# Register-load tables laid out on multiples of 16 words, and VectorE's addition moved to the head of its slot, in a pre-norm attention and mixture-of-experts block

## The diff under test

Each row of `table` now has 144 words. The row of `T_ROW` starts at word 0 of its row, that of `T_EXP` at word 4, that of `T_Y` at word 5, so that the loads of a turn begin at `it * 16` in all three; the three rows are copied from PSUM by three instructions where there was one. TensorE loads 20 values a turn where it loaded 19. `within` and `done` hold only the 27 counts that GpSimd uses, and GpSimd loads them with one instruction. On VectorE the addition into `Y` moves ahead of the multiply `h` in each slot, and the update of the index column stays behind it. A new semaphore, `s_y`, counts additions, and the down product waits for it; `s_acc` is now raised by the index update, and the loads of `XS` and GpSimd wait for it as before.

```diff
@@ -35,11 +35,13 @@
 HALVES = TOKENS // HALF
 AHEAD = 5
 AFTER = AHEAD + TURNS - 1
-LEAD = 5
+WLEAD, YLEAD = 4, 5
+SPAN = 144
 PARTS = 3
 PAD_ROWS = 8
 YROW = D + 2
 T_ROW, T_EXP, T_Y = 0, 1, 2
+LAST = [b for b in range(BLOCKS) if b < 4 or b >= BLOCKS - 4 or (not 16 <= b < 52 and b % 2 == 1) or b % 4 == 3]
 
 
 C_IDENT, C_TRI, C_MASK = 0, P, 2 * P
@@ -161,10 +163,10 @@
         item = sb("item", [P, 3])
         item_b = sb("item_b", [P, 1])
         item_r = sb("item_r", [P, 2])
-        within = sb("within", [P, BLOCKS], BF16)
+        within = sb("within", [P, len(LAST)], BF16)
         table_f = sb("table_f", [P, 3])
-        table = sb("table", [1, 3, LEAD + P], I32)
-        done = sb("done", [1, BLOCKS], I32)
+        table = sb("table", [1, 3, SPAN], I32)
+        done = sb("done", [1, len(LAST)], I32)
 
         XS = sb("XS", [P, BODY, ROW])
         Y = sb("Y", [P, (BLOCKS + 1) * YROW])
@@ -225,7 +227,7 @@
         xs = [sem(f"xs{j}") for j in range(BODY)]
         ysc = [sem(f"ysc{j}") for j in range(4)]
         s_T, s_xhT, s_gu, s_silu, s_h = sem("s_T"), sem("s_xhT"), sem("s_gu"), sem("s_silu"), sem("s_h")
-        s_D, s_acc = sem("s_D"), sem("s_acc")
+        s_D, s_y, s_acc = sem("s_D"), sem("s_y"), sem("s_acc")
         h_gu, h_silu, h_h, h_d, h_add = sem("h_gu"), sem("h_silu"), sem("h_h"), sem("h_d"), sem("h_add")
         yl = [sem(f"yl{q}") for q in range(NQ)]
         c_sum, c_out, s_out = sem("c_sum"), sem("c_out"), sem("s_out")
@@ -291,7 +293,7 @@
                 sp.dma_start(routed[bass.ds(at, P), :], pad[:, 0, :]).then_inc(t_pads, 16)
 
             def rows(it):
-                return values(sp, table[0:1, T_ROW, bass.ds(it * BODY + LEAD, BODY)], EXPERTS * REGION)
+                return values(sp, table[0:1, T_ROW, bass.ds(it * BODY, BODY)], EXPERTS * REGION)
 
             def load(it, at, first):
                 for j in range(BODY):
@@ -330,13 +332,11 @@
                             Z[:, q, t, k, :], None).then_inc(scat[q % 2], 16)
 
 
-            last = [b for b in range(BLOCKS) if b < 4 or b >= BLOCKS - 4 or (not 16 <= b < 52 and b % 2 == 1) or b % 4 == 3]
             pool.wait_ge(t_table, 2)
-            need = [pool.value_load(done[0:1, b:b + 1], min_val=1, max_val=ITEMS) for b in last]
+            need = nc.values_load_multi_w_load_instructions(done[0:1, :], engines=(pool.engine,), min_val=1, max_val=ITEMS)[1]
             for b in range(BLOCKS):
-                if b == 0 or b - 1 in last:
-                    at = next(i for i in range(len(last)) if last[i] >= b)
-                    wait_apart(pool, s_acc, need[at])
+                if b == 0 or b - 1 in LAST:
+                    wait_apart(pool, s_acc, need[sum(a < b for a in LAST)])
                 nc.gpsimd.indirect_dma_start(
                     results, bass.IndirectOffsetOnAxis(ap=Y[:, b * YROW + D:b * YROW + D + 1].bitcast(U32), axis=0),
                     Y[:, b * YROW:b * YROW + D], None).then_inc(ysc[b % 4], 16)
@@ -478,7 +478,7 @@
         def _(dve):
             nc.vector.memset(ones[:, :], 1.0)
             nc.vector.memset(chosen_all[:, :], 0.0)
-            nc.vector.memset(table[0:1, :, 0:LEAD], 0).then_inc(t_table, 1)
+            nc.vector.memset(table[0:1, :, :], 0).then_inc(t_table, 1)
             nc.vector.memset(eps[:, :], LN_EPS)
             nc.vector.memset(pad[:, :, :], 0.0).then_inc(t_pad, 1)
             nc.vector.memset(V[:, :, :, D:D + 1], 1.0).then_inc(s_ones, 1)
@@ -710,13 +710,15 @@
 
             def gather(n, j, y):
 
+                dve.wait_ge(s_D, n + 1)
+                wait(dve, s_y, n)
+                part = Y[:, bass.ds(y, D)]
+                nc.vector.scalar_tensor_tensor(part, pY, XS[:, j, D + 1:D + 2], part, ALU.mult, ALU.add).then_inc(s_y, 1)
+
+            def gather_row(n, j, y):
                 wait(dve, s_acc, n)
                 index = Y[:, D:].bitcast(U32)[:, bass.ds(y, 1)]
-                nc.vector.tensor_tensor(index, XS[:, j, D:D + 1], index, ALU.add)
-                dve.wait_ge(s_D, n + 1)
-                part = Y[:, bass.ds(y, D)]
-                nc.vector.scalar_tensor_tensor(part, pY, XS[:, j, D + 1:D + 2], part,
-                                               ALU.mult, ALU.add).then_inc(s_acc, 1)
+                nc.vector.tensor_tensor(index, XS[:, j, D:D + 1], index, ALU.add).then_inc(s_acc, 1)
 
             def shared_h(i, pair=0):
                 dve.wait_ge(h_silu, i + 1)
@@ -760,15 +762,17 @@
             dve.wait_ge(t_v, 6)
             nc.vector.scalar_tensor_tensor(item_r[:, 1:2], item_b[:, :], float(P), item_r[:, 0:1], ALU.mult, ALU.add).then_inc(t_v, 1)
             nc.vector.tensor_scalar(table_f[:, T_Y:T_Y + 1], item_b[:, :], float(BLOCKS), float(YROW), ALU.min, ALU.mult)
-            nc.vector.tensor_scalar(within[:, :], CN[:, C_BLOCK:C_BLOCK + BLOCKS], item_b[:, :], None, ALU.is_ge)
+            nc.vector.tensor_scalar(within[:, :], CN[:, C_BLOCK:C_BLOCK + len(LAST)], item_b[:, :], None, ALU.is_ge)
             dve.wait_ge(t_v, 7)
             nc.vector.tensor_scalar(table_f[:, T_ROW:T_ROW + 1], item_r[:, 1:2], float(P), float(EXPERTS * REGION),
                                     ALU.add, ALU.min).then_inc(t_tab, 1)
             shared_h(1, 1)
             shared_add(0)
             dve.wait_ge(t_row, 1)
-            nc.vector.tensor_copy(done[0:1, :], pZ[0:1, 64:64 + BLOCKS])
-            nc.vector.tensor_copy(table[0:1, :, LEAD:], pZ[0:1, P:4 * P].rearrange("p (a c) -> p a c", a=3)).then_inc(t_table, 1)
+            nc.vector.tensor_copy(done[0:1, :], pZ[0:1, 64:64 + len(LAST)])
+            for a, lead in ((T_EXP, WLEAD), (T_Y, YLEAD), (T_ROW, 0)):
+                i = nc.vector.tensor_copy(table[0:1, a, lead:lead + P], pZ[0:1, (a + 1) * P:(a + 2) * P])
+            i.then_inc(t_table, 1)
 
             for i in range(1, AHEAD):
                 if i + 1 < AHEAD:
@@ -784,19 +788,22 @@
                         shared_h(it + (AHEAD - 1))
                     if j == 9:
                         shared_add(it + (AHEAD - 1))
+                    if not (first and j < YLEAD):
+                        gather(n - YLEAD, (j - YLEAD) % BODY, y[j])
                     if not (first and j < 2):
                         hidden(n - 2, (j - 2) % BODY)
-                    if not (first and j < LEAD):
-                        gather(n - LEAD, (j - LEAD) % BODY, y[j])
+                    if not (first and j < YLEAD):
+                        gather_row(n - YLEAD, (j - YLEAD) % BODY, y[j])
 
             body(0, True)
             with dve.Fori(1, TURNS) as it:
                 body(it, False)
-            y = values(dve, table[0:1, T_Y, ITEMS:ITEMS + LEAD], BLOCKS * YROW)
-            for k in range(LEAD):
+            y = values(dve, table[0:1, T_Y, ITEMS:ITEMS + YLEAD], BLOCKS * YROW)
+            for k in range(YLEAD):
+                gather(ITEMS - YLEAD + k, BODY - YLEAD + k, y[k])
                 if k < 2:
                     hidden(ITEMS - 2 + k, BODY - 2 + k)
-                gather(ITEMS - LEAD + k, BODY - LEAD + k, y[k])
+                gather_row(ITEMS - YLEAD + k, BODY - YLEAD + k, y[k])
 
 
 
@@ -1035,16 +1042,16 @@
             def down(n, j, w):
 
                 pe.wait_ge(s_xhT, n + 4)
-                wait(pe, s_acc, n)
+                wait(pe, s_y, n)
                 nc.tensor.matmul(pY, xhT[:, (j + 3) % 2, 1, :], WF[:, 2 * EXP_DIM:][:, bass.ds(w, D)],
                                  start=True, stop=True).then_inc(s_D, 1)
 
-            def experts(it, start, count):
-                return values(pe, table[0:1, T_EXP, bass.ds(it * BODY + start, count)], (EXPERTS - 1) * F_EXP)
+            def experts(it, count):
+                return values(pe, table[0:1, T_EXP, bass.ds(it * BODY, count)], (EXPERTS - 1) * F_EXP)
 
             def body(it, first):
 
-                w = experts(it, 1, BODY + 3)
+                w = experts(it, BODY + WLEAD)
                 for j in range(BODY):
                     n = it * BODY + j
 
@@ -1081,7 +1088,7 @@
             pe.wait_ge(t_tab, 1)
             for a in (T_ROW, T_EXP, T_Y):
                 nc.tensor.matmul(pZ[0:1, (a + 1) * P:(a + 2) * P], table_f[:, a:a + 1], ident, start=True, stop=True)
-            nc.tensor.matmul(pZ[0:1, 64:64 + BLOCKS], ones[:, 0:1], within[:, :], start=True, stop=True).then_inc(t_row, 1)
+            nc.tensor.matmul(pZ[0:1, 64:64 + len(LAST)], ones[:, 0:1], within[:, :], start=True, stop=True).then_inc(t_row, 1)
 
 
 
@@ -1093,7 +1100,7 @@
             body(0, True)
             with pe.Fori(1, TURNS) as it:
                 body(it, False)
-            w = experts(TURNS, 1, 4)
+            w = experts(TURNS, WLEAD)
             for k in range(4):
                 if k < 3:
                     transposes(ITEMS + k, 0, k, rows=False)
@@ -1141,7 +1148,7 @@
     consts[0:EXPERTS, C_CUM:C_CUM + EXPERTS] = i[:EXPERTS] <= e
     consts[0:EXPERTS, C_STRICT:C_STRICT + EXPERTS] = i[:EXPERTS] < e
     consts[0:EXPERTS, C_ONE:C_ONE + EXPERTS] = i[:EXPERTS] == e
```

(2 more changed lines are left out.)

## What the kernel has to compute

```python
x = x + attention(_layernorm(x))            # linear attention: 16 heads, elu + 1
xf = _layernorm(x).reshape(N, C)            # N = 4096, C = 128
logits = einsum('nc,ec->ne', xf, router_w)  # 16 experts
top_vals, top_idx = top_k(logits, 2)
gates = sigmoid(top_vals)
gate, up = split(einsum('nc,ech->neh', xf, gate_up_w), 2)
out_all = einsum('neh,ehc->nec', silu(gate) * up, down_w)
moe = einsum('ne,nec->nc', w_full, out_all) # w_full: the gates at the two chosen experts
shared = (silu(xf @ sg.T) * (xf @ su.T)) @ sd.T
x = x + moe + shared
```

## Where the time went without the edit

| | |
|---|---|
| time, median of 3 runs | 301.48 us (299.83 to 303.75) |
| the profiled execution's own time | 301.07 us |
| its span | 299.2 us |
| mean granted clock of TensorE | 0.906 |
| busy: TensorE, VectorE, ScalarE, GpSimd | 81%, 57%, 41%, 41% |
| chain that ended last | PE 55%, DVE 23%, issue 14% |
| expert loop, five turns | about 131 to 262 us |

### Profiler output for the unedited kernel

How to read it: one execution, slowest core, us unless ns; L and a number is a source line. 1 busy time by engine, 2 the same in 40 slices (tenths; PEclk the granted TensorE clock), 3 DMA queues, 4 the chain that set the end, 5 groups by cost and what they waited for, 6 DMA issues and landing times.

```text
span 299.2 us, 5629 instructions
## 1 busy us (share of the span) xinstructions
PE 243.6 (81%) x1315; PEld 180.4 (60%) x1316; DVE 171.8 (57%) x758; ACT 122.3 (41%) x319; POOL 123.0 (41%) x132
## 2 busy tenths in 40 slices
PE   7998999888978889959939993997599489959961
PEld 2566777766765546837528652774466277638951
DVE  4688888889887645414513551453255326532596
ACT  2785756666452131124513550444155235521210
POOL 0000057777777677403432541365155353771000
PEclk9999899999997966978987996999799979987996
DMA  7999941111111114542311331133023221114944
GB/s 247 436 245 187 356 129 47 53 53 53 48 53 58 45 52 124 104 107 74 86 49 43 81 93 43 45 97 88 18 71 89 71 68 38 53 53 132 394 168 168
DMA packets 26775, 33.07 MB, mean 111 GB/s; under 512 B 4465, under 2 KB 20978, under 8 KB 26626
## 3 DMA queue, kind: packets, MB, share of 16 engines
q1 hardware_dynamic: 20050, 21.69, 25.5%
q0 software_dynamic: 4096, 8.46, 8.6%
q10 hardware_dynamic: 2608, 2.68, 2.8%
HBM read 15.74 MB, written 12.75 MB: 95 GB/s over the span
## 4 chain that ended last, share of the span: by engine, by line
PE 55%; DVE 23%; issue 14%; ACT 2%; POOL 2%; DMA 2%; DVEq 1%; POOLq 0%; SPq 0%
PE pKVN L1039 11%; PE pZ L1032 7%; PE pQ L1032 6%; PE pN L847 3%; PE pZ L833 3%; PE pKV L857 3%; DVE ZB L528 3%; PE pKVN L847 2%; PE pZ L929 2%; POOL routed L328 2%; PE pT L1022 2%; DVE c_stat L488 2%; PE pT L833 2%; DVE att L555 2%; PE pKV L936 2%
## 5 line engine op out<-in xcount | busy, mean ns | idle before, releaser
L340 POOL DMA_INDIRECT results<-Y x64 | 61.3, 957 | 85.5 <-DVE Y L718 67.0
L328 POOL DMA_INDIRECT routed<-ZB,ROWS x64 | 61.5, 962 | 61.7 <-DVE ROWS L624 41.5
L1039 PEld LDWEIGHTS pKVN<-WF,xhT 128*128 128x128 f32 x160 | 27.5, 203 | 33.3 <-issue 31.3
L1039 PE MATMUL pKVN<-WF,xhT 128*128 x160 | 38.7, 326 | 7.9 <-DVE Y L718 2.7
L708 DVE TENSOR_TENSOR h<-pQ,sg 128x128 f32<-128x128 f32 x40 | 11.6, 291 | 45.9 <-ACT sg L439 30.0
L434 ACT COPY xhT<-pT 128x256 f32<-128x256 f32 (+1 forms) x42 | 15.2, 362 | 51.4 <-PE pT L1025 47.0
L708 DVE TENSOR_TENSOR h<-pZ,sg 128x128 f32<-128x128 f32 x40 | 11.7, 291 | 33.9 <-ACT sg L439 32.6
L1022 PE MATMUL pT<-CN,XS 128*128 128x128 f32 x40 | 12.2, 304 | 22.9 <-issue 22.9
L718 DVE SCALAR_TENSOR_TENSOR Y<-pKVN,XS,Y 128x128 f32 x80 | 27.9, 349 | 3.0 <-PE pKVN L1039 2.3
L1032 PE MATMUL pZ<-WF,xhT 128*128 x80 | 27.1, 424 | 0.0
L1032 PE MATMUL pQ<-WF,xhT 128*128 x80 | 26.0, 409 | 0.2 <-ACT xhT L434 0.2
(11 more groups left out here) (150 smaller groups left out, 482.3 us busy)
## 6 DMA issues: line engine op xcount, KB each, us to landing
XS<-routed SPq DMA_DIRECT2D x80, 65.0 KB, 1.9
Y<-pad SPq DMA_DIRECT2D x1, 4160.0 KB, 25.3
ZB<-results SPq DMA_DIRECT2D x8, 512.0 KB, 7.0
WF<-w_ffn SPq DMA_DIRECT2D x1, 3456.0 KB, 14.4
routed<-pad SPq DMA_DIRECT2D x33, 65.0 KB, 12.6
X<-x SPq DMA_DIRECT2D x8, 256.0 KB, 5.5
out<-X ACTq DMA_DIRECT2D x8, 256.0 KB, 2.3
routed<-ZB,ROWS POOLq DMA_INDIRECT x64, 2.3
```

What stands on the lines that cost most here:

```text
L328: nc.gpsimd.indirect_dma_start(routed, bass.IndirectOffsetOnAxis(ap=ROWS[:, q, t, k:k + 1], axis=0), Z[:, q, t, k, :], None).then_inc(scat ...
L340: nc.gpsimd.indirect_dma_start(results, bass.IndirectOffsetOnAxis(ap=Y[:, b * YROW + D:b * YROW + D + 1].bitcast(U32), axis=0), Y[:, b * Y ...
L1039: nc.tensor.matmul(pY, xhT[:, (j + 3) % 2, 1, :], WF[:, 2 * EXP_DIM:][:, bass.ds(w, D)], start=True, stop=True).then_inc(s_D, 1)
```

## Expected

The prediction took TensorE's down-product chain and its register-load standstills between turns of the expert loop as the bound: 301.5 - 9 (loads) - 2 (loop head) - 3 (clock) - 3 (addition first), about 284.5 us, range 276 to 292.

## Timing with the edit

Run time went down by 9.0%.

The kernel after takes 276.74 us (median of 10 runs), the kernel before 301.91 us beside it; the ratio is 0.9105, 95% interval 0.9052 to 0.9157, a saving of 27.0 us on 301.9. The ratio is taken from the fast runs of both kernels alone, since the executions of the kernel after spread from 272.9 to 282.1 us; by the medians the saving is 25.2 us. The forecast was 284.5 us, 17 us less than before; the ratio puts the kernel at 274.9 us, under the 276 at which the forecast's range began. The profiled execution of after took 278.73 us, with a span of 276.9 us, so it is one of the longer ones, and two spans compared (299.2 and 276.9) show 22.3 us of the saving.

The account below looks back on a forecast made before the run.

Parts of the forecast that it names:

- That the standstills are TensorE's register load: Between turns of the expert loop TensorE stands still 4.7 to 5.1 us, four times, for its register load.
- those two loads were hidden behind it: At turn boundaries, VectorE's register load, 1.3 us after the change, hides behind TensorE's.
- the price of the short load: TensorE's twenty words take 2.4 us for 4.6; 2.2 us saved at each of four turn boundaries, 9 us.
- The 1.9 us at the loop's head: Ahead of the first turn, TensorE's load ended 1.9 us after the first XS row landed; that wait goes.
- The clock, 3 us: TensorE's slow clock behind long standstills costs some 2 us a turn; half-length standstills spare part, 3 us in all.
- VectorE's addition moved ahead of the multiply, 3 us over 80 slots: In each slot the addition no longer waits for silu: 1.21 us for 1.24, more in shared-work slots, 3 us.
- GpSimd's 27 counts in one load: GpSimd's 27 loads end before its first scatter is due, so nothing is gained.
- The strongest way to a slower end: Five loads each gain 0.25 us; the later multiply holds transposes 0.08 us a slot, 6 us: 309 us; slower 0.02.

## Review

### Why the prediction was right in direction and too small in size

The main cause is TensorE's register load at the head of each turn. With its table row on a multiple of sixteen words it went from 4.59 to 1.44 us (medians), although it loads one word more, and the standstills of TensorE at the four turn boundaries went from 19.4 to 6.7 us. With that one row placed a word further on, and every other part of the change kept, the kernel was back at 300.1 us, 0.996 of the kernel before.

- That the standstills are TensorE's register load, and that an aligned start makes it short: right. With VectorE's and SyncE's loads short and TensorE's long hardly anything was gained (0.996), so those two loads were hidden behind it, as forecast. The aligned table alone, with VectorE's and GpSimd's parts left as before, gave 17.6 of the 27.0 us.
- The step that failed is the price of the short load. The prediction took sixteen words as one burst of 1.25 us and the four behind it at up to 1.1 us, 2.4 us in all. Loads measured by themselves, of GpSimd from a tensor of zeros, show groups of four: 16 words from word 0, 4 or 8 took 1.28, 1.06 and 1.08 us, where a burst of sixteen that wants a multiple of sixteen would have had 4 and 8 as dear as 1 (4.35 us); 4 words from word 0 took 0.32 us and from word 1 0.96 us. TensorE's twenty words took 1.44 us, the standstills shrank by 3.2 us each and not by 2.2: 12.7 us for 9. The sixteen aligned words of `pad_at` could not tell a burst of sixteen from four groups of four, and the prediction settled on the first. The Trainium skill (Runtime: NRT & Kernel Launch, section Instruction fetch mechanics) gives about 200 ns a register, even in bulk, for loads of registers from HBM. These loads read a table in SBUF; here misplaced starts came near that figure (4.59 us for 19 words is 0.24 us a word), and aligned ones did not (1.44 us for 20 is 0.07 us a word).
- The 1.9 us at the loop's head, waited for the load once the first row of `XS` had landed: right, but too small for what it changes. Before, TensorE's first transpose started 1.9 us after the landing; after, it starts on the landing, and with TensorE's row misplaced 2.25 us were waited there again. From that landing to the first addition passed 8.3 us before, 4.7 after and 8.6 with the row misplaced: 3.5 us saved. The 1.6 beyond the wait go with the clock, granted 0.66 from 130 to 140 us before and 0.83 after. The loop's end became 1.7 us shorter (1.1 with the aligned table alone), with five words on VectorE in 0.62 us for 1.22 and four on TensorE in 0.34 for 1.12. The prediction left that out.
- The clock, 3 us: a half-length standstill spares it only at times. In the profiled execution it still fell behind three of four standstills of 1.5 to 1.8 us (granted 0.66 over the next 5 us) and stayed at 1.00 behind one; in another execution of the same work it stayed up behind two. The sum of the four intervals between additions at a boundary was 8.5 us with the fall and 6.8 without, so 1.7 us each time. In size the term was about right: with TensorE's row misplaced the boundaries took 17.2 us more than after, 13.8 of them standstill, which leaves 3.4. What decides it from one boundary to the next stays open. It is a part only of the spread of the kernel's times, 272.9 to 282.1 us: of the 6.3 us between the two executions' spans, 1.6 lie at the boundaries, 3.0 ahead of the first addition and 1.6 behind the last.
- VectorE's addition moved ahead of the multiply, 3 us over 80 slots: the size was right for the order alone (2.8 us, with the table as before), but by luck. The prediction took 0.03 us from every slot, 2.4 us, and plain slots, those without a piece of the shared expert, stay mostly at 1.22 to 1.26 us. The slots that hold a piece of the shared expert fell from about 1.6 to 1.3 us, since the addition no longer stands behind silu; outside the boundaries that is 3.1 us over the loop. With the order alone 1.6 us were lost again at the boundaries (47.7 to 49.3), where the clock fell further. On top of the aligned table the same order is worth more: the ratio goes from 0.9416 to 0.9196, 6.6 us. Of these, 3.8 us are in the slots outside the boundaries (77.0 to 73.2). At the boundaries, the sum of four intervals where the clock stayed up was 7.6 us with the aligned table alone and 6.6 to 6.9 with the order too, about 0.8 us apiece; where it fell there was no difference (8.4 for 8.3 to 8.6). The rest is not located.
- GpSimd's 27 counts in one load, put at nothing: neither confirmed nor refuted. With 27 single loads the kernel took 0.9196 of before (0.9132 to 0.926), with one load 0.9105 (0.9052 to 0.9157).
- The strongest way to a slower end, words still one by one and the multiply holding the transposes, did not occur: the multiply, now behind the addition, delayed no plain slot.

By ratios on 301.9 us: 17.6 us from the table where 14 were forecast (boundaries, head, clock), 6.6 from the order on top of it where 3 were, 2.7 not resolved where none was. That adds up to 27, and the forecast to 17. By the medians of the same kernels the three shares are 18.7, 4.9 and 1.6 us. They also depend on what is put in first: with all else in place, moving TensorE's row off its aligned start cost 25.8 us, and the order with the old table gave 2.8.

### What to carry to other kernels

Look for TENSOR_LOAD on the sequencers of the engine that sets a loop's pace: it is not counted as busy and shows only as "issue". Start each load on a multiple of four words and round its count up to one (on GpSimd 20 words took 1.30 us, 19 took 1.75 us, and 16 from word 1 took 4.35 us); aligning any engine but the one that waits was worth nothing here. The kernel itself was measured only with turns that begin on multiples of sixteen; that four is enough is read from the loads by themselves. When VectorE serves two chains in a slot, put first what frees a buffer that TensorE needs next, and price it in the slots with extra work, not in the plain ones.

### What was not expected of the hardware

A register load costs as if it moved four words at a time from a start on a multiple of four words, about 0.26 to 0.32 us a group, and one word at a time, 0.24 to 0.27 us each, from starts at word 1 or 2: 4 words took 0.32 against 0.96 us. One load of sixteen words from word 2 took 21.2 us; seen once. TensorE's granted clock, 1.00 inside the turns, was 0.66 over the 5 us behind standstills of 1.50, 1.80 and 1.71 us, and stayed at 1.00 behind one of 1.69 us in the same execution. Behind the second of them TensorE resumed at 175.2 us, and the clock was 1.00 (2.4 GHz) until 176, 0.50 (1.2 GHz) from 177 to 179 and 1.00 again from 180.
